# Kernel preparation by single tiles, with its loads in ScalarE's queue, in an 8-core recurrent layer kernel

### Which function is being tuned?

```python
def layer(x, ...):                          # x: 16 x 2048 x 2048, fp32
    xn = layernorm(x)
    s = recurrent(xn, ...)                  # low rank: 8 states, 32 hidden numbers
    g = silu(ffn(xn, kernel, bias))
    return x + s * g

def ffn(x, kernel, bias):                   # kernel: 2048 x 2048
    bq, xq = fake_quant(bias, 8, -1), fake_quant(x, 8, -1)
    kq = fake_quant(kernel, 8, 0)           # one scale for each column
    y = relu(einsum('bsd,df->bsf', xq, kq) + bq)
    return fake_quant(y, 8, -1)
```

### Which lines change?

One tile at a time.

`k_pair` becomes `k_step`, which takes one tile through its maximum, scale and rounding, with the copies of the two tiles before in between. DVE now copies every second half (`h == 1`), ACT the first, and the scale takes three small operations for each tile instead of four for each pair. Loads from the fifth tile on are issued by ACT behind the step that frees their buffer, and a sixth buffer (`x_t[1]`) is used once. Copies wait for the staged constants from tile 13 on only, `c_big` is loaded ahead of the fourth tile, and 16 products with the ones matrix become one `tensor_reduce` and one product. The parts of `sums`, `k_rows` and `p_wg` are separated by engine and set at other steps.

```diff
-        early = [x_t[2], x_t[3], g_t, t1, xc_t[1]]
-        kslot = [(early[n % 5] if n < 10 else early[(n - 10) % 3])[:] for n in range(ND)]
+        slots = [x_t[2], x_t[3], g_t, t1, xc_t[1], x_t[1], x_t[2], x_t[3], g_t, t1, xc_t[1], x_t[2], x_t[3], g_t, x_t[2], x_t[3]]
+        kslot = [v[:] for v in slots]
...
-        def load_k(n):
-            free = f"kq16_{n - 5}" if 5 <= n < 13 else f"kq16_{n - 3}" if n >= 13 else None
-            Y.dma(lambda e: e.dma_start(out=kslot[n], in_=dker[128 * n:128 * (n + 1), :]), d_k[n], free, mark=f"k{n}")
+        def load_k(n, queue):
+            prior = max((m for m in range(n) if slots[m] is slots[n]), default=None)
+            queue.dma(lambda e: e.dma_start(out=kslot[n], in_=dker[128 * n:128 * (n + 1), :]), d_k[n],
+                      None if prior is None else f"kq16_{prior}", mark=f"k{n}")
...
+        def v_bws():
+            V.put(lambda e: e.tensor_reduce(bws[:], bw[:].rearrange("p (j r) -> p r j", r=40), AX, OP.add), "bw", mark="bws")
...
-            for j in range(ND):
-                P.put(lambda e, j=j: e.matmul(py[0][:, 0:40], onesf[:], bw3[:, j, :], start=(j == 0),
-                                              stop=(j == ND - 1), skip_group_check=True), "bw",
-                      mark="c40_mm" if j == ND - 1 else None)
+            P.put(lambda e: e.matmul(py[0][:, 0:40], onesf[:], bws[:], start=True, stop=True, skip_group_check=True), "bws",
+                  mark="c40_mm")
...
+        def k_scale(n):
+
+            c = slice(n, n + 1)
+            V.put(lambda e: e.scalar_tensor_tensor(kam[:, c], kam[:, c], TINY, kam[:, c], OP.is_le, OP.max), prev=True)
+            V.put(lambda e: e.tensor_single_scalar(ksc[:, c], kam[:, c], 1.0 / 127.0, OP.mult), prev=True)
+            V.put(lambda e: e.reciprocal(kinv[:, c], ksc[:, c]), prev=True, mark=f"kinv{n}")
...
-            if h == 1 and n % 2 == 0:
-                V.put(lambda e: e.tensor_single_scalar(out, src, -MAGIC, OP.add), f"kT{n}_{h}", "wout4", "wup2",
-                      mark=f"kc{n}_{h}")
+            staged = "wup2" if n >= 13 else None
+            if h == 1:
+                V.put(lambda e: e.tensor_single_scalar(out, src, -MAGIC, OP.add), f"kT{n}_{h}", staged, mark=f"kc{n}_{h}")
             else:
-                S.put(lambda e: e.activation(out, src, AF.Identity, bias=cm1536[:], scale=1.0), f"kT{n}_{h}", "wout4",
-                      "wup2", "cm1536", mark=f"kc{n}_{h}")
+                S.put(lambda e: e.activation(out, src, AF.Identity, bias=cm1536[:], scale=1.0), f"kT{n}_{h}", staged,
+                      "cm1536", mark=f"kc{n}_{h}")
...
         load_x(0)
-        for n in range(5):
-            load_k(n)
-        load_x(1)
+        load_k(0, Y)
+        load_k(1, Y)
+        load_k(2, Y)
         Y.dma(lambda e: e.dma_start(out=kqf[:, :, 864:1024], in_=dbig.rearrange("p (j r) -> p j r", r=160)), d_b, mark="big")
+        load_k(3, Y)
+        load_k(4, S)
+        load_k(5, S)
...
+        def k_step(n):
+            k_max(n)
+            k_scale(n)
+            if n >= 2:
+                k_copy(n - 2, 1)
+            k_quant(n)
+            if n >= 1:
+                k_copy(n - 1, 0)
+            k_turn(n)
+
+        k_step(0)
+        load_k(6, S)
         v_amax(0)
         s_quant_x(0)
+        k_step(1)
+        load_k(7, S)
+        bias_numbers()
+        k_step(2)
+        load_k(8, S)
         v_ixb(0)
+        k_step(3)
+        load_k(9, S)
+        v_bws()
+        k_step(4)
+        load_k(10, S)
+        p_sums()
+        k_step(5)
+        load_x(1)
+        v_sums()
+        k_step(6)
+        load_k(11, S)
+        p_half(0, 0, 0)
+        p_half(0, 0, 1)
...
+        k_step(10)
...
         p_half(0, 1, 0)
         p_half(0, 1, 1)
+        v_evac(0, 0)
+        k_step(11)
+        load_k(14, S)
+        v_amax(1)
+        k_rows(2)
+        k_step(12)
+        load_k(15, S)
+        s_rows(2)
+        s_quant_x(1)
+        v_evac(0, 1)
+        p_wg()
+        k_step(13)
...
         p_half(0, 2, 0)
         p_half(0, 2, 1)
+        k_step(14)
         load_x(2)
+        k_step(15)
+        k_rows(3)
+        k_copy(14, 1)
+        k_copy(15, 0)
+        k_copy(15, 1)
+        s_rows(3)
         load_x(3)
...
```

More of the change, by code:

```diff
@@ L151, in build_nc @@
         gsum = sb("gsum", [128, 32], F32)
+        bws = sb("bws", [128, 40], F32)
         hfS = sb("hfS", [128, 128], F32)
@@ L262, in v_decay, with p_sums, v_sums @@
             V.put(lambda e: e.tensor_scalar(decay[:], decay[:], dec[:, 3:4], None, OP.mult), prev=True, mark="decay")
-        def sums():
+        def v_bws():
+            V.put(lambda e: e.tensor_reduce(bws[:], bw[:].rearrange("p (j r) -> p r j", r=40), AX, OP.add), "bw", mark="bws")
+        def p_sums():
             for j in range(ND):
                 P.put(lambda e, j=j: e.matmul(pt[:, 0:32], onesb[:], gext3[:, j, 0:32], start=(j == 0),
-                                              stop=(j == ND - 1), skip_group_check=True), "gext0",
+                                              stop=(j == ND - 1), skip_group_check=True), "gext0", "bmax",
                       mark="cs_mm" if j == ND - 1 else None)
-            for j in range(ND):
-                P.put(lambda e, j=j: e.matmul(py[0][:, 0:40], onesf[:], bw3[:, j, :], start=(j == 0),
-                                              stop=(j == ND - 1), skip_group_check=True), "bw",
-                      mark="c40_mm" if j == ND - 1 else None)
+            P.put(lambda e: e.matmul(py[0][:, 0:40], onesf[:], bws[:], start=True, stop=True, skip_group_check=True), "bws",
+                  mark="c40_mm")
+        def v_sums():
             V.put(lambda e: e.tensor_single_scalar(gsum[:], pt[:, 0:32], 1.0 / D, OP.mult), "cs_mm", mark="gsum")
@@ L277, in sums, with v_ccol @@
             P.put(lambda e: e.transpose(pt[:, 0:CH], hfS[:], eyef), "hfS_c", "gsum", "consts", mark="ccol_t")
+        def v_ccol():
             V.put(lambda e: e.tensor_copy(ccol[:], pt[:, 0:1]), "ccol_t", mark="ccol")
@@ L283, in bias_numbers @@
                   mark="bmax1")
-            P.put(lambda e: e.transpose(pt[:, 0:CH], bst[:, 0:1].to_broadcast([128, 128]), eyef), "bmax1", "ccol",
+            P.put(lambda e: e.transpose(pt[:, 0:CH], bst[:, 0:1].to_broadcast([128, 128]), eyef), "bmax1",
                   mark="bmaxT")
@@ L292, in bias_numbers @@
             V.put(lambda e: e.tensor_scalar(bcf[:], bcq[:], bst[:, 3:4], None, OP.mult), prev=True, mark="bcf")
-        kam, kinv, ksc, keq = (kst[:, ND * i:ND * (i + 1)] for i in range(4))
+        kam, kinv, ksc = (kst[:, ND * i:ND * (i + 1)] for i in range(3))
         def k_max(n):
             V.put(lambda e: e.tensor_reduce(kam[:, n:n + 1], kslot[n], AX, OP.max, apply_absolute_value=True), f"k{n}")
[L300 to L305, removed]
+        def k_scale(n):
[3 more added lines that the diff above has]
+            V.put(lambda e: e.reciprocal(kinv[:, c], ksc[:, c]), prev=True, mark=f"kinv{n}")
         def k_quant(n):
             S.put(lambda e: e.activation(k16[n % 2], kslot[n], AF.Identity, bias=c1536[:], scale=kinv[:, n:n + 1]),
-                  f"kinv{n // 2}", "c1536", f"kT{n - 2}_1" if n >= 2 else None, mark=f"kq16_{n}")
+                  f"kinv{n}", "c1536", f"kT{n - 2}_1" if n >= 2 else None, mark=f"kq16_{n}")
         def k_turn(n):
@@ L331, in k_rows @@
                                             kinv[:, c].unsqueeze(2).unsqueeze(3).to_broadcast([128, 4, 2, 1]), OP.mult),
-                  "bz_fill", "bcf", f"kinv{2 * q + 1}", mark=f"bz{q}")
+                  "bz_fill", "bcf", f"kinv{4 * q + 3}", mark=f"bz{q}")
             for b in range(4):
@@ L335, in k_rows @@
                                               stop=(b == 3), skip_group_check=True),
-                      f"bz{q}", f"brow{q - 1}" if q else None, mark=f"bzT{q}" if b == 3 else None)
-            S.put(lambda e: e.activation(brow[:, 512 * q:512 * (q + 1)], pu[0:64, :], AF.Identity, bias=0.0, scale=1.0),
-                  f"bzT{q}", mark=f"brow{q}")
+                      f"bz{q}", "wg" if q == 3 else f"brow{q - 1}" if q else None, mark=f"bzT{q}" if b == 3 else None)
             for b in range(4):
@@ L341, in k_rows, with s_rows @@
                                                  ksc[:, 4 * q + b:4 * q + b + 1].to_broadcast([128, 128]), eyef),
-                      f"kinv{2 * q + 1}", f"sc{q - 1}" if q else "scan-1", mark=f"ksT{q}" if b == 3 else None)
+                      f"kinv{4 * q + 3}", f"sc{q - 1}" if q else "scan-1", mark=f"ksT{q}" if b == 3 else None)
+        def s_rows(q):
+            S.put(lambda e: e.activation(brow[:, 512 * q:512 * (q + 1)], pu[0:64, :], AF.Identity, bias=0.0, scale=1.0),
+                  f"bzT{q}", mark=f"brow{q}")
             S.put(lambda e: e.activation(sc_bc[:, 512 * q:512 * (q + 1)], pt[:], AF.Identity, bias=0.0, scale=1.0),
@@ L349, in p_wg, with v_wg @@
                                               stop=(j == ND - 1), skip_group_check=True),
```

(60 more changed lines are left out.)

### Where does the old version spend its time?

One profiled execution on the slowest core, in us unless ns is written; L12 is line 12 of the kernel. 1 busy time (PEld: TensorE's weight loads), 2 busy tenths in 40 slices (PEclk: granted clock), 3 DMA queues, 4 the chain that ended last, 5 costly groups with the idle time before them and its releaser, 6 DMA issues.

```text
span 704.2 us, 10561 instructions; the slowest of 8 cores (696.7 to 704.2 us)
## 1 busy us (share of the span) xinstructions
PE 605.9 (86%) x3927; PEld 298.2 (42%) x3927; DVE 521.2 (74%) x1168; ACT 460.6 (65%) x371; POOL 373.0 (53%) x579
## 2 busy tenths in 40 slices
PE   0252817779999999999999999999999999999991
PEld 0142615434444444444444444444444444444440
DVE  4427664358888888888888888888888888888642
ACT  1261967587777777777767777777777777777742
POOL 3332110056666666666666666666666666666632
PEclk9855768899999999999999999999999999999996
DMA  8972709316666666766666666677666666776421
GB/s 261 301 230 29 239 1 232 126 31 180 180 180 180 182 182 177 188 182 182 182 179 182 181 182 182 182 183 185 184 180 187 187 184 183 187 182 185 114 81 61
DMA packets 146900, 119.97 MB, mean 170 GB/s; under 512 B 134432, under 2 KB 136480, under 8 KB 136608
## 3 DMA queue, kind: packets, MB, share of 16 engines
q1 hardware_dynamic: 146704, 118.76, 61.1%
q10 hardware_dynamic: 144, 0.52, 0.2%
HBM read 52.17 MB, written 33.55 MB: 122 GB/s over the span
## 4 chain that ended last, share of the span: by engine, by line
PE 79%; DVE 7%; DMA 6%; ACT 5%; POOL 1%; issue 1%; SPq 0%; POOLq 0%; DVEq 0%; ACTq 0%
PE py L434 62%; DMA kq<-c_big 4%; PE px L487 4%; PE py L442 3%; DVE kst L298 3%; PE pu L479 2%; PE px L556 2%; ACT junk L308 2%; ACT k L308 1%; PE py L270 1%; PE px L518 1%; DMA x<-L_ffn_kernelT 1%; DMA g<-L_ffn_kernelT 1%; PE px L314 1%; ACT kq L325 1%; DVE t L374 1%
## 5 line engine op out<-in xcount | busy, mean ns | idle before, releaser
L434 PE MATMUL py<-kq,ixT 128*128 128x512 bf16 x2048 | 478.3, 381 | 0.0
L434 PEld LDWEIGHTS py<-kq,ixT 128*128 128x128 bf16 x2048 | 188.9, 98 | 228.3 <-issue 36.6
L569 POOL TENSOR_TENSOR x<-x,g 128x512 f32<-128x512 f32 x128 | 172.3, 1377 | 132.5 <-DVE g L563 132.5
L451 DVE CUSTOM_DVE_ANT_0 t<-py,sc_bc,st 128x512 f32<-128x512 f32 x96 | 71.7, 746 | 47.8 <-PE py L434 42.9
L525 ACT ACTIVATE junk<-px 128x2048 bf16<-128x2048 f32 x32 | 60.0, 1876 | 60.0 <-PE px L518 60.0
L465 ACT ACTIVATE q<-t,st 128x2048 uint8<-128x2048 f32 x32 | 64.1, 2002 | 52.6 <-DVE st L461 52.6
L403 ACT ACTIVATE xc<-x,st 128x2048 f32<-128x2048 f32 x32 | 64.1, 2002 | 52.3 <-DVE st L380 50.6
L472 ACT ACTIVATE px<-xc,ln 128x512 f32<-128x512 f32 x128 | 80.4, 672 | 7.0 <-PE px L356 4.7
L563 DVE TENSOR_TENSOR g<-px,g 128x512 f32<-128x512 f32 x128 | 79.3, 682 | 4.1 <-ACT g L466 4.1
L374 DVE BATCH_NORM_STATS2 t<-x 128x6 f32<-128x512 f32 x128 | 81.2, 676 | 0.0
L396 POOL TENSOR_SCALAR zix<-xc,ln 128x2048 bf16<-128x2048 f32 x32 | 65.4, 2045 | 25.7 <-ACT xc L403 22.1
(11 more groups left out here) (140 smaller groups left out, 613.1 us busy)
## 6 DMA issues: line engine op xcount, KB each, us to landing
x<-L_attn_x SPq DMA_DIRECT2D x32, 1024.0 KB, 5.1
out<-x SPq DMA_DIRECT2D x32, 1024.0 KB, 5.0
x<-L_ffn_kernelT SPq DMA_DIRECT2D x8, 1024.0 KB, 7.1
g<-L_ffn_kernelT SPq DMA_DIRECT2D x4, 1024.0 KB, 6.4
t<-L_ffn_kernelT SPq DMA_DIRECT2D x2, 1024.0 KB, 13.9
xc<-L_ffn_kernelT SPq DMA_DIRECT2D x2, 1024.0 KB, 14.4
kq<-c_big SPq DMA_DIRECT2D x1, 1280.0 KB, 28.5
cst<-c_small ACTq DMA_DIRECT2D x1, 512.0 KB, 8.7
```

Of the source, the lines that this page charges most:

```text
L434: P.put(lambda e, j=j, first=first: e.matmul(bank[:], ixT[c % 2][:, 128 * j:128 * (j + 1)], kq[:, D * j + 512 * q:D * j + 512 * (q + 1)], ...
L451: V.put(lambda e: e.tensor_tensor_reduce(t1[:, 512 * q:512 * (q + 1)], py[q % 2][:], sc_bc[:, 512 * q:512 * (q + 1)], 1.0, 0.0 if q == 0 e ...
L569: G.put(lambda e, q=q: e.tensor_tensor(x_t[c % 4][:, 512 * q:512 * (q + 1)], x_t[c % 4][:, 512 * q:512 * (q + 1)], g_t[:, 512 * q:512 * (q ...
```

### How long did it take before?

| measured | value |
|---|---|
| median of 3 runs | 706.79 us (705.76 to 708.77) |
| profiled execution, its time | 705.77 us |
| its span on the slowest core | 704.2 us (cores: 696.7 to 704.2 us) |
| PE busy | 605.9 us (86%) |
| DVE busy | 521.2 us (74%) |
| ACT busy | 460.6 us (65%) |
| POOL busy | 373.0 us (53%) |

### What did the forecast say?

DVE was to bound the part before PE's unchanged rhythm: from 11 us, 56 plus 22 us of work ends near 89 us; 10 us of stalls puts the last rounding near 100, 29 us earlier, giving 679 us (666 to 692).

### Did it help?

Run time stayed within half a per cent, up by 0.44%.

The changed kernel took 709.84 us (707.2 to 713.77, 12 runs), the kernel before 706.68 us (12 runs). The ratio is 1.0044, with a 95% interval of 1.0024 to 1.0065: slightly slower, where 679 us had been forecast. A few executions of a kernel fall into a slower state of the chip (three of the ten of the kernel before that ran beside the experiments, at 741 to 793 us), and all ratios here leave them out. In its profiled execution it took 707.2 us, with a span of 705.8 us on the slowest core (core 7; 695.6 to 705.8 us).

What follows compares the result with a forecast made beforehand.

Steps and rivals of the forecast that it cites:

- The end moves with the last rounding of a tile: Whole kernel: the end shifts as much as the rhythm's start, which hangs on the last matrix tile's rounding, ending at 129.7 us.
- The rhythm: From 240 to 640 us: PE busy 399.86 of 400 us at full clock, which the change leaves alone.
- The work of DVE and ACT for each tile puts the last rounding near 100 us: Before the rhythm: DVE bounds at 3.5 us a tile, ACT close behind; last rounding 29 us earlier than 129.7 us.
- 56 us of DVE's work for 16 tiles: DVE before the rhythm: 2.28 us maximum, about 0.5 us small operations and 0.69 us copy, 3.5 us a tile.
- 22 us of other work: DVE before the rhythm: estimate for statistics, maxima of chunks 0 and 1, bias numbers and first evacuations.
- some 10 us of stalls: Before the rhythm: 10 us or so added for in-order engines, PE at half clock among the turning and first loads.
- The copies' waits for staged constants: First copies' waits of 11.4 to 12.2 us for POOL's folding of constants; the change removes them for the first 13 tiles.
- In-order engines, PE at half clock among the turning and the first loads will cost 10 us or so: Before the rhythm: allowance added to DVE's stall-free finish at about 89 us, putting the last rounding near 100 us.
- the sixteenth tile has three steps' time to land, so no load should be last: Tile loads before the rhythm: even the sixteenth tile should land in time, within three steps.
- The way to the other side: Block products between turns hold back PE, then ACT and DVE; tiles keep some 6 us spacing and time ends at 708 us.
- A chance of 0.03 for slower: Whole kernel: chance given to slower, beside 0.93 for faster by over 0.5% and 0.04 for within 0.5%.

### Why was the prediction wrong?

**What set the measured outcome.** The time went up by 0.4% because the tile loads in ACT's queue ran beside chunk 0's transposing transfers, with their packets of 256 bytes, in SP's queue. The transfer that PE needs for its first block product took 46.2 us instead of 11.2 us, PE stood 25.0 us in front of that product, and the turning of the tiles stood behind it. That ate all that the rest of the change had won. With the loads back in SP's queue and nothing else altered, the kernel took 673.33 us; with the loads left in ACT's queue and the two transposing transfers replaced by plain copies of the same bytes, 679.45 us. So the cost comes from the two kinds of transfer meeting in two queues; how the engines lose the time there, by the packets' size or by the transposing itself, is not shown.

**The end moves with the last rounding of a tile: right.** From the end of the last rounding to the end of the span it is 574.5 us before, 571.4 after, 572.9 with the loads in SP's queue and 571.4 with plain copies. The rhythm keeps its length within 3.1 us; what differs is its start (129.7, 134.4, 99.0 and 106.2 us).

**The work of DVE and ACT for each tile puts the last rounding near 100 us: right for all but the queue, its closeness in part luck.** The prediction summed 56 us of DVE's work for 16 tiles, 22 us of other work and some 10 us of stalls. With the loads in SP's queue the last rounding ended at 99.0 us. The work for a tile was as summed (2.28 us for the maximum, 0.53 us for three small operations, 0.67 us for a copy). From 11 to 97 us DVE was busy 72.0 us and idle 14.0 us, so it had less other work and more stalls than the sum said, and the two errors cancel in great part. The copies' waits for staged constants are gone from the trace, as said.

**"In-order engines, PE at half clock among the turning and the first loads will cost 10 us or so": this step failed.** The sum had one term for all stalls, and nothing in it for what loads in a second queue do to the transfers of the first. The rows of before could not show it, since loads and transposing transfers stood in one queue there. Measured was one stall of 25.0 us on PE, for a transposing transfer 46.2 us under way, and a last rounding at 134.4 us instead of 99.0 us with the loads in SP's queue: the queue alone cost 35.4 us. Of these, 28.2 us went away with plain copies in place of the transposing transfers (106.2 us). The prediction did look at transfers ("the sixteenth tile has three steps' time to land, so no load should be last"), but only at the tile loads as DVE meets them. In the changed kernel's trace that held behind tile 3: DVE waited for no tile there, though tile 9 was 41.6 us under way, as DVE itself stood still then. The late transfer was one that the prediction did not count.

**The way to the other side: its time was right by luck, its cause was not.** 708 us was named for block products put between the turns that hold back PE. PE was held back there, but by the transfer and not by the product's place: with that product moved three tiles later the kernel took 709.01 us, as another wait, of DVE for chunk 1's x, of 29.7 us, took its place, and with the product in its place and the loads in SP's queue the wait was gone. A chance of 0.03 for slower was much too small for a change that puts 12 MB of loads beside another stream.

What the move to ACT's queue could bring was small. With the loads in SP's queue SP was held 11.9 us by each of chunk 0's two transposing transfers, and DVE still waited only 0.4 us in all for tiles. The Trainium skill's page "DMA: Bandwidth & Descriptors" says in "Issuing engines are not separate DMA queues" that starting transfers from several engines saves only the time of issuing them. This case's runs agree that the transfers themselves gain nothing, and show in addition a loss of about 36 us (709.84 against 673.33 us).

### What carries over to other kernels?

A second queue brought no second set of transfer engines here (both queues together filled the same 16): before loads are moved to one, look at what the first queue carries at that time, and with what packet size. A transposing transfer of small packets that another engine waits for is best kept with nothing large beside it in another queue, so put the loads in its own queue, ahead of it or behind it. Where an engine runs in order, one late transfer in front of the common work can cost its whole delay (32.7 us more for the transfer, 32.6 us more for the core, between two cores of one execution), and moving the instruction that waits helps only if nothing else in those queues is needed soon.

### What did the runs show of the hardware?

With transposing transfers of small packets in one queue and tile loads of large ones in the other, the changed kernel's transfer engines moved 145 GB/s from 50 to 88 us. With all loads in SP's queue, the same kinds one after the other, they moved 278 GB/s from 22 to 52 us. The share of busy time was about full in both (1.13 and 1.05 of 16 engines). So the loss is not only in turns taken, and a full DMA share does not tell the throughput; the GB/s beside it does.

How badly two queues collide varies from core to core in one execution: chunk 0's transposing transfer took 19.5 to 52.2 us in the run with the first block product moved three tiles later. The cores' spans went from 674.9 to 708.6 us there; with the loads in SP's queue they went from 667.7 to 671.9 us.

The granted clock that a row lists need not be the speed of the work in it. From 60 to 70 us the changed kernel's row lists 1.00 (2.4 GHz). Yet the only matmuls in it, 16 turns behind 3.7 us of idle PE, took 1.89 us, as 16 turns did at a listed 0.50 (1.2 GHz) in the kernel before. The 16 turns right behind the block product, which had kept PE busy for 5.7 us until 94 us, took 1.06 us. Why the listing differs, no run shows.
